# Deformable convolution: 192 channels contracted as 128 rows plus paired 64-row tiles, and normalisation placed ahead of the output step

**Profiler page.** How to read it: one execution, slowest core, us unless ns; L and a number is a source line. 1 busy time by engine, 2 the same in 40 slices (tenths; PEclk the granted TensorE clock), 3 DMA queues, 4 the chain that set the end, 5 groups by cost and what they waited for, 6 DMA issues and landing times. The chain is left out here.

```text
span 1335.4 us, 31900 instructions
## 1 busy us (share of the span) xinstructions
PE 1020.8 (76%) x12650; PEld 804.6 (60%) x12651; DVE 631.2 (47%) x1361; ACT 403.7 (30%) x717; POOL 120.6 (9%) x162
## 2 busy tenths in 40 slices
PE   7847706776620799999939999999925189999997
PEld 5637706776520577777726777777724167777775
DVE  4646686696530222222214444444268644444433
ACT  3433305585100111111103222222131044455553
POOL 0000000000127000000041111100003000000000
PEclk9965555597655899999969999999965589999999
DMA  2111100000692111111010000000002000000000
GB/s 61 30 18 19 13 0 4 3 0 2 193 281 77 30 32 32 35 35 35 27 44 13 13 13 12 12 0 0 7 13 73 11 1 1 7 7 6 7 13 13
DMA packets 52132, 39.81 MB, mean 30 GB/s; under 512 B 30978, under 2 KB 47106, under 8 KB 51746
## 3 DMA queue, kind: packets, MB, share of 16 engines
q1 hardware_dynamic: 47074, 28.68, 8.1%
q0 software_dynamic: 4992, 10.23, 2.4%
HBM read 24.73 MB, written 12.58 MB: 28 GB/s over the span
## 5 line engine op out<-in xcount | busy, mean ns | idle before, releaser
L978 PE MATMUL et_pH<-ffn_wf,et_xT 96*128 x320 | 116.3, 508 | 3.7 <-DVE et_xT L1018 0.6
L1691 PE MATMUL mx_pF<-mx_yC,all_w 97*128 97x256 f32 x384 | 98.0, 404 | 1.4 <-ACT mx_yC L1605 0.8
L1196 PE MATMUL dc_pY<-dc_yk,dc_sm 128*128 128x192 f32 x576 | 95.7, 327 | 0.7 <-ACT dc_sm L1135 0.7
L1196 PEld LDWEIGHTS dc_pY<-dc_yk,dc_sm 128*128 128x128 f32 x576 | 93.4, 190 | 3.8 <-issue 3.8
L1174 PE MATMUL dc_pK<-conv_wd,dc_tC 96*128 96x432 f32 x256 | 94.8, 529 | 0.0
L1906 DVE TENSOR_REDUCE mx_nmz<-mx_pS 128x8 f32<-128x2048 f32 x24 | 55.0, 2293 | 83.4 <-PE mx_pS L1736 83.4
L956 ACT ACTIVATE et_hid<-et_pH 128x768 f32<-128x768 f32 x40 | 32.5, 811 | 199.2 <-PE et_pH L978 199.2
L1026 DVE COPY et_ys<-et_pO 128x192 f32<-128x192 f32 x40 | 14.3, 358 | 156.9 <-PE et_pO L995 156.9
L1691 PEld LDWEIGHTS mx_pF<-mx_yC,all_w 97*128 97x128 f32 x384 | 73.4, 199 | 23.8 <-issue 8.8
L995 PEld LDWEIGHTS et_pO<-ffn_wp,et_hT 128*128 128x128 f32 x480 | 80.2, 190 | 11.7 <-issue 1.4
L978 PEld LDWEIGHTS et_pH<-ffn_wf,et_xT 96*128 96x128 f32 x320 | 58.6, 193 | 46.1 <-issue 15.0
(11 more groups left out here) (274 smaller groups left out, 1939.2 us busy)
## 6 DMA issues: line engine op xcount, KB each, us to landing
ffn_wf<-in_wf SPq DMA_DIRECT2D x8, 576.0 KB
ffn_wp<-in_wp SPq DMA_DIRECT2D x8, 576.0 KB
tokens_by_expert<-re_zero SPq DMA_DIRECT2D x1, 3840.0 KB, 15.0
et_xs<-tokens_by_expert SPq DMA_DIRECT2D x40, 96.0 KB, 1.9
outputs_by_expert<-et_ys POOLq DMA_DIRECT2D x40, 96.0 KB, 1.9
dp_xs<-in_x SPq DMA_DIRECT2D x8, 192.0 KB
delta_V<-delta_Vt SPq DMA_DIRECT2D x96, 16.0 KB
out<-mx_yo SPq DMA_DIRECT2D x8, 192.0 KB, 2.1
```

What stands on the lines that cost most here:

```text
L978: last = pe.matmul(pH[:, a, 0:HW], xT[x][:, h, :], f["wf"][:, h, ds(e, 1), a * HW:(a + 1) * HW].rearrange("p e c -> p (e c)"), start=h == ...
L1196: last = pe.matmul(y3[:, t, :], sm[:, q, t * P:(t + 1) * P], yk[:, q % 2, (q // 2) * C:(q // 2 + 1) * C], start=q == 0, stop=q == NK - 1)
L1691: last = pe.matmul(bank[:, a, :], w1[:, h, col + a * P:col + (a + 1) * P], yC[x][:, h, :], start=h == 0, stop=h == 1)
```

**Timings so far.**

- median of 3 runs: 1335.37 us (1330.29 to 1336.38)
- profiled execution, its own time: 1337.04 us
- its span: 1335.4 us
- TensorE matmul busy, whole kernel: 1020.8 us, 76%
- VectorE busy: 631.2 us, 47%
- ScalarE busy: 403.7 us, 30%
- mean granted clock: 0.841
- convolution stage: about 696 to 955 us of the span

**Reference program.**

```python
def _ln_c(v, eps=1e-06):
    m = jnp.mean(v, axis=1, keepdims=True)
    s = jnp.var(v, axis=1, keepdims=True)
    return (v - m) / jnp.sqrt(s + eps)

x = x + _L0_conv_ref(_ln_c(x), ...)          # delta-rule attention
t = _to_tokens(x)
t = t + _L0_ffn_ref(_ln_t(t), ...)           # experts, 2 of 8 per token
x = _from_tokens(t, x)
x = x + _L1_conv_ref(_ln_c(x), ...)          # this stage, on z = _ln_c(x):
#   offset (18 ch), mask (9 ch) = 3x3 convolutions of z; offset clipped to +-4, mask = 2*sigmoid
#   p[c,k] = bilinear samples of z at (tap k + offset), times mask
#   out = einsum('bckhw,ock->bohw', p, proj_w) + proj_b, then batch norm, GELU
t = _to_tokens(x)
t = t + _L1_ffn_ref(_ln_t(t), ...)           # token mixture
```

**Change tried.** The 192 channels are now laid out as rows 0 to 127 and a rest of 64, which is held twice, in rows 0 to 63 and 64 to 127, in `wd`, `wom` and (for the two token tiles) in `tC`. For each part q the two token tiles write two PSUM buffers: first both 128-row matmuls, then both 64-row matmuls, one in the upper and one in the lower half of the rows. Odd parts use `pM[0]` and `pM[1]`, which the turning uses too, so the turning now waits for the last copy of `yk`. The transposes to channel-major are five instead of four, and `tP` is copied in two pieces. VectorE's normalisation of image b+2 stands before the output step of b instead of after the matrices of b+1.

```diff
-        tC = p.sb("tC", [HC, 2, L])
-        tP = p.sb("tP", [HC, 2, PADW, PADW])
+        tC = p.sb("tC", [P, 3, P])
+        tP = p.sb("tP", [P, 2, PADW, PADW])
...
-        pC = p.ps("pC", [HC, 2, L])
+        pC = p.ps("pC", [P, 4, P])
...
+        def bank(q, t):
+
+            return (pM[t][:].rearrange("p a c -> p (a c)") if q % 2 else pK[t][:])[:, 0:QK]
...
-                nc.scalar.copy(tC[:], pC[:]).then_inc(s_tc, 1)
+                nc.scalar.copy(tC[:], pC[:, 0:3, :]).then_inc(s_tc, 1)
                 since(act, s_of, b)
-                nc.scalar.copy(tP[:, :, 1:1 + SIDE, 1:1 + SIDE], pC[:].rearrange("p h (y x) -> p h y x", y=SIDE)).then_inc(s_tp, 1)
+                for h, rows in enumerate((P, P // 2)):
+                    last = nc.scalar.copy(tP[0:rows, h, 1:1 + SIDE, 1:1 + SIDE],
+                                          pC[0:rows, 2 * h:2 * h + 2, :].rearrange("p a (y x) -> p (a y) x", x=SIDE))
+                last.then_inc(s_tp, 1)
...
-                for t in range(TPB):
-                    for q in range(4):
-                        act.wait_ge(s_k, 8 * b + 4 * t + q + 1)
+                for q in range(4):
+                    for t in range(TPB):
+                        act.wait_ge(s_k, 8 * b + 2 * q + t + 1)
                         if t == 0 and q == 0:
                             since(act, s_y, b)
-                        nc.scalar.copy(yk[:, t, q * QK:(q + 1) * QK], pK[q % 2][:, 0:QK]).then_inc(s_yk, 1)
+                        nc.scalar.copy(yk[:, t, q * QK:(q + 1) * QK], bank(q, t)).then_inc(s_yk, 1)
...
                 for t in range(TPB):
-                    for h in range(2):
-                        last = pe.transpose(pC[:, h, t * P:(t + 1) * P], tn[:, t, h * HC:(h + 1) * HC], k["ident"][:])
+                    pe.transpose(pC[:, t, :], tn[:, t, 0:P], k["ident"][:])
+                pe.transpose(pC[:, 2, :], tn[:, 1, C - P:C], k["ident"][:])
+                for t in range(TPB):
+                    last = pe.transpose(pC[0:C - P, 2 + t, :], tn[:, t, P:C], k["ident"][:])
                 last.then_inc(s_tt, 1)
...
-                    last = pe.matmul(pF[OMP * q:OMP * q + OMP, 0:L].rearrange("p (y x) -> p y x", y=SIDE), wom[:, h, tap, :],
-                                     tP[:, h, dy:dy + SIDE, dx:dx + SIDE], start=n < 4, stop=n >= 2 * TAPS - 4)
+                    rows = (P, P // 2)[h]
+                    last = pe.matmul(pF[OMP * q:OMP * q + OMP, 0:L].rearrange("p (y x) -> p y x", y=SIDE), wom[0:rows, h, tap, :],
+                                     tP[0:rows, h, dy:dy + SIDE, dx:dx + SIDE], start=n < 4, stop=n >= 2 * TAPS - 4)
...
-                for t in range(TPB):
-                    for q in range(4):
-                        since(pe, s_yk, 8 * b + 4 * t + q - 1)
-                        for h in range(2):
-                            last = pe.matmul(pK[q % 2][:, 0:QK], tC[:, h, t * P:(t + 1) * P], wd[:, h, q * QK:(q + 1) * QK],
-                                             start=h == 0, stop=h == 1)
-                        last.then_inc(s_k, 1)
+                for q in range(4):
+                    cols = slice(q * QK, (q + 1) * QK)
+                    if q > 1:
+                        pe.wait_ge(s_yk, 8 * b + 2 * q - 2)
+                    for t in range(TPB):
+                        pe.matmul(bank(q, t), tC[:, t, :], wd[:, 0, cols], start=True, stop=False)
+                    for t in range(TPB):
+                        rows = slice(t * P // 2, (t + 1) * P // 2)
+                        pe.matmul(bank(q, t), tC[rows, 2, :], wd[rows, 1, cols], start=False, stop=True).then_inc(s_k, 1)
 
             def turn(b):
+                pe.wait_ge(s_yk, 8 * b + 8)
...
             def sample(b):
-                pe.wait_ge(s_yk, 8 * b + 8)
                 pe.wait_ge(s_smv, HALF * b + HALF)
...
                     v.tensor_copy(dst, src).then_inc(s_smv, 1)
+                if exists(b + 2, B):
+                    norm(b + 2, x)
                 v.wait_ge(s_y, b + 1)
                 v.tensor_tensor(y[:, ds(2 * b, 2), :], y3, bcast(pb[:], 1, TPB), ALU.add).then_inc(s_out, 1)
                 if exists(b + 1, B):
                     matrices(b + 1)
-                if exists(b + 2, B):
-                    norm(b + 2, x)
...
+def rest_twice(w):
+
+    w = np.asarray(w).reshape(C, -1)
+    return np.stack([w[0:P], np.tile(w[P:C], (2, 1))], axis=1)
```

More of the change, by code:

```diff
@@ L2000, in program @@
             q = Pool(nc, conv, "conv")
-            cw = {"wom": q.sb("wom", [HC, 2, TAPS, OMP]), "bom": q.sb("bom", [P, 1]), "sum4": q.sb("sum4", [P, OM]), "wd": q.sb("wd", [HC, 2, TAPS * C]),
+            cw = {"wom": q.sb("wom", [P, 2, TAPS, OMP]), "bom": q.sb("bom", [P, 1]), "sum4": q.sb("sum4", [P, OM]), "wd": q.sb("wd", [P, 2, TAPS * C]),
                   "pb": q.sb("pb", [P, C]), "base": q.sb("base", [P, TPB, 2 * TAPS]), "grid": q.sb("grid", [P, SIDE])}
@@ L2078, in layouts @@
     io.update({
-        "wom": np.pad(halves(om.transpose(1, 2, 3, 0).reshape(C, TAPS * OM)).reshape(HC, 2, TAPS, OM),
+        "wom": np.pad(rest_twice(om.transpose(1, 2, 3, 0).reshape(C, TAPS * OM)).reshape(P, 2, TAPS, OM),
                       ((0, 0), (0, 0), (0, 0), (0, OMP - OM))),
@@ L2082, in layouts @@
         "sum4": np.tile(np.eye(OMP, dtype=np.float32)[:, :OM], (P // OMP, 1)),
-        "wd": halves(f["L1_conv_proj_w"].reshape(C, C, TAPS).transpose(1, 2, 0)),
+        "wd": rest_twice(f["L1_conv_proj_w"].reshape(C, C, TAPS).transpose(1, 2, 0)),
         "pb": rows(f["L1_conv_proj_b"]),
```

**Outcome.** New time over old: 1.043, so slower.

The changed kernel takes 1394.7 us (median; 1391.09 to 1396.72) against 1335.88 for the kernel before: a ratio of 1.043, 95% interval 1.037 to 1.049, slower.

The account below looks back on a forecast made before the run. The prediction took TensorE to bound the convolution, so what leaves its queue leaves the end, eight times. Savings of 30.7 us less costs of 5.7 gave -25, hence 1310 us, range 1300 to 1325.

Parts of the forecast that it names:

- the strongest way to the other side: Offset convolution: alternating 128-row and 64-row tiles might stop overlapping, 7.7 us an image, 43 more, kernel near 1353; slower 0.08.
- The contraction: Channel contraction: 64-row passes run two abreast, so 8 of 32 passes vanish, 3.0 us an image, 23.7 in all.
- The normalisation: VectorE's normalisation moves into its 13.97 us wait under sampling, giving back TensorE's 7.0 us wait over the stage.
- The small costs: Convolution stage: a fifth transpose, 1.2 us in all, and the turning's wait for the last two evacuations, 3.5 in all.
- The 1 us for loading the larger weights: Weight loads: both weight tensors take 128 rows for 96, 0.5 MB more beside the expert loads, about 1 us.

**Why the prediction was wrong.**

The forecast was 1310 us, faster; the kernel takes 1394.7. The main cause: in the offset convolution, matmuls on tiles of 128 and of 64 rows now stand in turn, and such neighbours do not overlap. The 36 passes of an image rose from 2.36 to 9.93 us. With those matmuls back at 128 rows, and all else of the change kept, the kernel took 1330.4 us; with the unequal heights alone put into the kernel before, it took 1403.3. The Trainium skill has a rule that fits, in TensorEngine Tiling (Array Packing), under Key Properties of the tiling modes: a change of mode, and not just of tile, drains TensorE. The trace agrees, with 0.55 us from each matmul to the next.

**The step that failed** was the one that left the offset convolution out of the sum. The prediction named its slowing as the strongest way to the other side, with a chance of 0.08 for slower, and then summed as if column groups overlap whatever their heights. No row of the kernel before showed them in turn: its four column groups had equal height, and so had the row groups of the token mixture. Overlap shown at equal height was carried over to unequal height. The diff gave neighbours different tiles in a stretch whose 2.36 us rested wholly on overlap; that was worth more than 8 in 100.

**The size of that rival was short too.** It was put at 7.7 us an image and 43 us in all, by passes one behind the other at 0.21. It was 9.93 and 66.4. The gap at each change adds about 0.12 to the 0.43 of two passes (an estimate: 0.36 us for 432 columns, taken to 256), 2.2 us an image. And the first image lost 13.4 us, 17.89 for 4.47, where the others lost 7.6. Both kernels run its passes at a granted clock of 0.50 (1.2 GHz), at which the loss is nearly doubled: that is the other 5.8 us. In the kernel before, the clock rose to 1.00 (2.4 GHz) just as the passes ended; in the changed kernel they ended at 716.7 us and the clock rose only between 720 and 725, which cost the contraction behind them about 2.4 us more. With the unequal heights alone in the kernel before, the first image's passes took the same 17.89 us at 0.50.

**The contraction: right mechanism, wrong size.** Two 64-row matmuls, one in each half of the rows, were to overlap and save 3.0 us an image. They overlap in full, the second starting 0.01 us after the first, but the four parts change height eight times. The contraction and what stands behind it were 11.7 us apart before (931.33 to 943.01 for the last image, whose turning follows without a wait) and 10.3 after: 1.4 saved.

```profile
931.33 11.85 PE L1174 MATMUL dc_pK<-conv_wd,dc_tC 96*128 96x432 f32 x32
943.01 4.67 PE L1186 MATMUL dc_pM<-all_ident,dc_smp 128*128 128x128 f32 x36
```

With the order of the halves swapped in every odd part, four changes instead of eight, it took 9.6 us. Each change cost about 0.2 us, so eight gave back 1.6 of the 3.0. This term of the sum was put at 23.7 us for eight images and was worth about 11.

**The normalisation: right.** TensorE's wait for it, 7.0 us over six images, was to vanish by moving the normalisation ahead of the output step, and it did. It is the move that did it: with the unequal heights alone put into the kernel before, and the normalisation where it was, all 7.0 us stayed, and with the offset matmuls back at 128 rows, and the normalisation moved, they were gone. The second image still waits, since its normalisation stands ahead of the loop and was not moved; with the offset matmuls back at 128 rows that wait was 3.2 us where the kernel before had 1.7, because the contraction ahead of it was shorter.

**The small costs: near.** A fifth transpose and the wait for the last copies of the contraction were put at 0.13 to 0.16 and 0.5 us an image. From the start of the transposes to the start of the turning went 0.48 us before and 1.26 after, the wait included: 0.78 for the 0.65 forecast; the wait is 4.1 us over seven images for 3.5. The 1 us for loading the larger weights could not be seen: the stage starts between 689 and 699 us in the traces of kernels that load the same weights.

Put together for the convolution stage: 66.4 us lost in the offsets, 11.4 gained by the rest, 55.0 longer. What the forecast summed for the stage was a gain of 26 us (its 25 with the 1 us for the weights, which load ahead of the stage, taken out). Offsets aside, the gain was 11 to 12, and the changes of height in the contraction, some 13 us over eight images, are nearly all of the shortfall. With the offset matmuls back at 128 rows the kernel took 1330.4 us, so the forecast of 1310 would have been missed without them too.

**What to carry to other kernels.**

Where matmuls overlap in row or column groups, look at the tile sizes of neighbours in TensorE's order, not only at the groups: order them so that equal sizes stand together (2.9 us here for 9.93), or fill the smaller ones up with zero rows (2.36). A shorter tile saves nothing by itself here: 18 passes of 64 rows took as long as 18 of 128. PE reads as fully busy through all of it. The sign is the distance from one matmul to the next, 0.55 us where overlapping groups gave 0.13, with every weight load idle for "issue" before it: 0.41 us here, where loads between equal tiles of the contraction sat idle 0.17.

**What the runs showed of the hardware.**

- Overlap across column groups was lost entirely between 128-row and 64-row tiles: 0.55 us from one matmul of 256 columns (two passes) to the next, against 0.13 (2.36 over 18) at equal height. Tiles of 96 and 64 rows gave the same 9.93 us for the 36 passes of an image as tiles of 128 and 64.
- A change between 128 and 64 rows costs about 0.12 us between 32-column tiles (an estimate, 0.55 less 0.43 for two passes) and 0.20 us between 128-column tiles of 432 columns. A 128-row pass after a 96-row one came after 0.36 us, as between equals.
- Two 64-row matmuls in the two halves of the rows, in fp32, overlapped in full: 0.01 us from one start to the other.
- TensorE can be shown busy 5.00 of 5.00 us and be held at a granted clock of 0.50: 17.89 us of alternating passes did not raise it, in the changed kernel and in the kernel before with the heights alone. With equal heights, or with one change of height, it rose before the passes ended or as they did, and they took 3.95 to 4.71 us.
